# Pixel loads on ScalarE's queue, bias second among the loads, head norm by Ln, Exp and a Newton step

**Profile.** The page is one execution under the profiler, slowest core; times in us unless marked ns, Lnnn a source line. Parts: engine busy times, 40 slices in busy tenths (PEclk is TensorE's granted clock), DMA queues, the critical chain, the costliest instruction groups (busy, mean ns, idle before and its releaser), DMA issues.

```text
span 450.8 us, 10482 instructions
## 1 busy us (share of the span) xinstructions
PE 365.3 (81%) x3418; PEld 329.9 (73%) x3419; DVE 262.5 (58%) x662; ACT 205.9 (46%) x512; POOL 274.9 (61%) x384
## 2 busy tenths in 40 slices
PE   4789767789999898998998886639999999889600
PEld 4779767678878787886887675529999989878500
DVE  4467222545666566665667653486665467666457
ACT  4333222447766566665666651225444155444200
POOL 5476344404778778878778899428676056667700
PEclk9699967969999999999899998657999999999955
DMA  7322566255536642565430000096222444443077
GB/s 271 105 69 68 94 94 117 62 63 107 93 86 91 114 104 78 85 114 86 126 112 1 1 1 1 0 399 239 69 71 74 120 125 135 129 127 103 22 203 225
DMA packets 33344, 47.17 MB, mean 105 GB/s; under 512 B 4538, under 2 KB 26750, under 8 KB 32528
## 3 DMA queue, kind: packets, MB, share of 16 engines
q1 hardware_dynamic: 28432, 34.84, 33.5%
q0 software_dynamic: 4864, 11.71, 8.2%
HBM read 23.59 MB, written 15.34 MB: 86 GB/s over the span
## 4 chain that ended last, share of the span: by engine, by line
POOL 36%; PE 31%; issue 19%; DVE 8%; DMA 3%; SPq 2%; POOLq 1%; ACT 0%; DVEq 0%
PE bank L1067 16%; POOL rr L549 10%; PE pair L1067 5%; POOL on L526 4%; POOL x_l L495 4%; PE bank L1295 3%; POOL att L534 3%; POOL parts L508 3%; POOL sq L542 2%; PE bank L1259 2%; POOL wsh_l L592 2%; POOL hn2T_l L565 2%; POOL rs L503 2%; DMA xr<-xt 2%; DVE h L1057 2%
## 5 line engine op out<-in xcount | busy, mean ns | idle before, releaser
L1157 PE MATMUL pair<-vx,PT 113*113 113x128 f32 x512 | 69.5, 279 | 1.6 <-issue 1.6
L900 DVE TENSOR_REDUCE smax<-bank 128x8 f32<-128x392 f32 x64 | 36.1, 564 | 48.9 <-PE bank L1136 48.7
L1157 PEld LDWEIGHTS pair<-vx,PT 113*113 113x113 f32 x512 | 61.6, 180 | 2.8 <-issue 1.8
L631 POOL DMA_INDIRECT picked<-by,bid x40 | 39.5, 988 | 28.0 <-DVE by L1046 18.2
L723 ACT ACTIVATE PT<-bank 113x456 f32<-113x456 f32 x64 | 35.3, 552 | 41.1 <-PE bank L1146 40.1
L1146 PE MATMUL bank<-cs,Sm 114*113 114x114 f32 x256 | 41.9, 286 | 11.5 <-DVE Sm L908 11.5
L549 POOL TENSOR_TENSOR rr<-ms,half_neg 128x16 f32<-128x16 f32 x16 | 46.7, 2916 | 1.3
L1079 PE MATMUL bank<-wt_h,x_h 128*98 128x256 f32 x96 | 31.9, 333 | 17.8 <-POOL x_l L495 11.2
L611 POOL DMA_INDIRECT slots_x<-hn2x,slot_u x32 | 34.9, 1092 | 18.4 <-issue 9.1
L526 POOL TENSOR_TENSOR on<-raw,rz 128x256 f32<-128x256 f32 x32 | 20.1, 629 | 42.2 <-DVE rz L943 42.2
L495 POOL TENSOR_TENSOR x_l<-xr,x_h 128x588 fp32r<-128x588 f32 x16 | 24.9, 1556 | 31.5 <-ACT x_h L643 31.5
(11 more groups left out here) (178 smaller groups left out, 1114.6 us busy)
## 6 DMA issues: line engine op xcount, KB each, us to landing
slots_x<-pad POOLq DMA_DIRECT2D x8, 642.5 KB, 7.0
bx<-slots_x SPq DMA_DIRECT2D x40, 128.5 KB, 2.1
xr<-xt SPq DMA_DIRECT2D x16, 294.0 KB, 3.9
Qs<-parts SPq DMA_DIRECT2D x48, 98.0 KB
Ks<-parts SPq DMA_DIRECT2D x48, 98.0 KB
we_raw<-we SPq DMA_DIRECT2D x4, 1024.0 KB, 7.8
yt<-picked SPq DMA_DIRECT2D x16, 196.0 KB
we_d<-we SPq DMA_DIRECT2D x1, 2048.0 KB, 10.7
```

The lines of the kernel that those rows point to most:

```text
L631: G.indirect_dma_start(out=picked, out_offset=bass.IndirectOffsetOnAxis(ap=bid[q][:], axis=0), in_=by[q][:], in_offset=None, bounds_check= ...
L900: V.tensor_reduce(smax[u % 2][:], score_of(u), AX.X, ALU.max).then_inc(maxed, 1)
L1157: last = T.matmul(bank[4 + b][0:JT, m * 2 * VN:(m + 1) * 2 * VN].rearrange("p (j n) -> p j n", j=2), PT[b][:, m, 0:JT], vx[i % NVX][:, :, ...
```

**Old kernel.**

| | before |
|---|---|
| runs, us | 452.29, 452.35, 455.34 |
| profiled execution, us | 452.69 |
| its span on the core, us | 450.8 |
| mean granted TensorE clock | 0.907 |

**Reference program.**

```python
h = patches @ W.T + b                        # 1568 tokens x 768 -> 256
q, k, v = split(layernorm(h) @ w_attn)
att = softmax(causal(q @ k.T / 8))           # 2 maps for each of the 16 heads
att = att[:, :, 0] - lambda_full * att[:, :, 1]
out = att @ v                                # 16 heads x 16
rms = rsqrt(mean(out * out, axis=-1) + EPS)  # the head norm, EPS = 1e-5
out = (1.0 - LAMBDA_INIT) * (out * rms * gamma)
h = h + out @ w_proj
x2 = layernorm(h)
h = h + top2_experts(x2) + sigmoid(x2 @ Wsg.T) * shared_expert(x2)
```

**Patch.** The loads of pixel tiles 2 to 15 are issued by ScalarE, two tiles ahead in its own `step`, instead of by SyncE. The bias is loaded ahead of the attention weights and the constants and has a semaphore of its own. VectorE's `qk_rest` stands ahead of `norm`. The head norm's inverse root, one power on GpSimd (128x16), becomes: scaling and EPS on VectorE, Ln and Exp(-0.5 x) on ScalarE, and three small operations and a product on GpSimd (a Newton step without its factor 1/2, which goes into `wpg`).

```diff
@@ sync @@
             load_x(1)
+            sp.dma_start(bias[:], tb.broadcast_to([TT, D])).then_inc(bias_in, 16)
+            sp.dma_start(cs[:], cst).then_inc(cst_in, 16)
             sp.dma_start(war[:], wa).then_inc(wa_in, 16)
-            sp.dma_start(cs[:], cst).then_inc(cst_in, 16)
-            sp.dma_start(bias[:], tb.broadcast_to([TT, D])).then_inc(small_in, 16)
...
-            for i in range(2, 10):
-                load_x(i)
-            for d in range(4 * PARTS):
-                if d % 4 == 0:
-                    load_x(10 + d // 4)
-                stack(0, d)
-            for g in range(1, NGRP):
+            for g in range(NGRP):
                 for d in range(4 * PARTS):
                     stack(g, d)
@@ gpsimd @@
             def head_norm(t):
-                pool.wait_ge(ms_done, t + 1)
-                G.tensor_tensor(ms2[:], ms[:], eps_sq[:], ALU.add).then_inc(ms2_done, 1)
-                pool.wait_ge(ms2_done, t + 1)
+
+                pool.wait_ge(r0_done, t + 1)
+                G.tensor_tensor(nt1[:], r0[:], r0[:], ALU.mult).then_inc(newton, 1)
+                pool.wait_ge(newton, 4 * t + 1)
+                G.tensor_tensor(nt2[:], nt1[:], ms2[:], ALU.mult).then_inc(newton, 1)
+                pool.wait_ge(newton, 4 * t + 2)
+                G.tensor_tensor(nt3[:], three[:], nt2[:], ALU.subtract).then_inc(newton, 1)
+                pool.wait_ge(newton, 4 * t + 3)
                 need(pool, ao_done, t)
-                G.tensor_tensor(rr[:], ms2[:], half_neg[:], ALU.pow).then_inc(rr_done, 1)
-                pool.wait_ge(rr_done, t + 1)
+                G.tensor_tensor(rr[:], r0[:], nt3[:], ALU.mult).then_inc(newton, 1)
+                pool.wait_ge(newton, 4 * t + 4)
@@ scalar @@
+            def load_x(i):
+                act.wait_ge(x_lo, i - 1)
+                act.wait_ge(x_hi, i - 1)
+                act.dma_start(xr[i % 2][:].rearrange("p k t -> p (k t)"), xt[i * 128:(i + 1) * 128, :]).then_inc(x_in[i % 2], 16)
...
                 if 0 <= i - 3 < NT:
                     keep_hT(i - 3)
+                if i + 2 < NT:
+                    load_x(i + 2)
                 if i + 1 < NT:
                     split_x(i + 1)
...
                 if (n := product_at(u, 3)) is not None:
                     part_1(n)
+                if (t := tile_at(u, 9)) is not None:
+                    act.wait_ge(ms2_done, t + 1)
+                    A.activation(lnr[:], ms2[:], ACT.Ln).then_inc(ln_done, 1)
+                    act.wait_ge(ln_done, t + 1)
+                    need(act, newton, 4 * t)
+                    A.activation(r0[:], lnr[:], ACT.Exp, scale=-0.5).then_inc(r0_done, 1)
@@ vector @@
-                    V.tensor_scalar(wpg[:], wpr[:], gam_sb[:], 4.0 * (1.0 - LAMBDA_INIT), ALU.mult, ALU.mult).then_inc(wp_g, 1)
+                    V.tensor_scalar(wpg[:], wpr[:], gam_sb[:], (1.0 - LAMBDA_INIT) / 2, ALU.mult, ALU.mult).then_inc(wp_g, 1)
...
             def embed_out(i):
                 b = i % 2
-                dve.wait_ge(small_in, 64)
+                dve.wait_ge(bias_in, 16)
...
-                if 0 <= i - 1 < NT:
-                    norm(i - 1)
                 if i - 1 in QK_STEP:
                     n = QK_STEP[i - 1]
                     qk_rest(n, bank[n % 2])
+                if 0 <= i - 1 < NT:
+                    norm(i - 1)
...
                 if (t := tile_at(u, 8)) is not None:
                     dve.wait_ge(sq_done, t + 1)
-                    need(dve, ms2_done, t)
                     V.tensor_reduce(ms[:], sq[:], AX.X, ALU.add).then_inc(ms_done, 1)
+                    dve.wait_ge(ms_done, t + 1)
+                    need(dve, newton, 4 * t - 2)
+                    V.tensor_scalar(ms2[:], ms[:], 1.0 / 16.0, EPS, ALU.mult, ALU.add).then_inc(ms2_done, 1)
```

More of the change, by code:

```diff
@@ L185, in build @@
         pad = ea("pad", [128, ROW])
-        half_neg = ea("half_neg", [128, 2 * HP])
-        eps_sq = ea("eps_sq", [128, 2 * HP])
+        half_neg = ea("half_neg", [128, 1])
+        three = ea("three", [128, 2 * HP])
         eps_1 = ea("eps_1", [128, 1])
@@ L213, in build @@
         ms2 = ea("ms2", [128, 2 * HP])
+        lnr = ea("lnr", [128, 2 * HP])
+        r0 = ea("r0", [128, 2 * HP])
+        nt1 = ea("nt1", [128, 2 * HP])
+        nt2 = ea("nt2", [128, 2 * HP])
+        nt3 = ea("nt3", [128, 2 * HP])
         rr = ea("rr", [128, 2 * HP])
@@ L275, in build @@
         wp_in = sem("wp_in")
-        small_in = sem("small_in")
+        small_in, bias_in = sem("small_in"), sem("bias_in")
         x_in = [sem(f"x_in{n}") for n in range(2)]
@@ L296, in build @@
             sem(n) for n in ("raw_kept", "rz_done", "on_done", "att_done"))
-        sq_done, ms_done, ms2_done, rr_done = (sem(n) for n in ("sq_done", "ms_done", "ms2_done", "rr_done"))
+        sq_done, ms_done, ms2_done, ln_done, r0_done, newton = (
+            sem(n) for n in ("sq_done", "ms_done", "ms2_done", "ln_done", "r0_done", "newton"))
         ao_done, ao_turned, aT_hi, aT_lo, projected = (
@@ L395, in load_x @@
             def load_x(i):
-                need(sp, x_lo, i - 1)
-                need(sp, x_hi, i - 1)
                 sp.dma_start(xr[i % 2][:].rearrange("p k t -> p (k t)"), xt[i * 128:(i + 1) * 128, :]).then_inc(x_in[i % 2], 16)
@@ L480, in _ @@
             G.memset(half_neg[:], -0.5).then_inc(pool_init, 1)
-            G.memset(eps_sq[:], 16.0 * EPS).then_inc(pool_init, 1)
+            G.memset(three[:], 3.0).then_inc(pool_init, 1)
             G.memset(pad[:, 0:D], 0.0).then_inc(pool_init, 1)
@@ L502, in h_inverse_root @@
                 pool.wait_ge(h_var, i + 1)
-                G.tensor_tensor(rs1[b][:], ve1[b][:], half_neg[0:TT, 0:1], ALU.pow).then_inc(h_root, 1)
+                G.tensor_tensor(rs1[b][:], ve1[b][:], half_neg[0:TT, :], ALU.pow).then_inc(h_root, 1)
             def part_2(n):
@@ L559, in h2_inverse_root @@
                 pool.wait_ge(ve2_done, t + 1)
-                G.tensor_tensor(rs2[:], ve2[:], half_neg[0:TT, 0:1], ALU.pow).then_inc(rs2_done, 1)
+                G.tensor_tensor(rs2[:], ve2[:], half_neg[0:TT, :], ALU.pow).then_inc(rs2_done, 1)
             def h2_low(t):
@@ L824, in setup @@
                 if i == 1:
-                    dve.wait_ge(small_in, 64)
+                    dve.wait_ge(small_in, 48)
                     V.tensor_tensor(lamt[:], lam_sb[:, 0:2, :], lam_sb[:, 2:4, :], ALU.mult).then_inc(lam_a, 1)
```

**After the run.**

| | before | after |
|---|---|---|
| median, us | 453.85 (4 runs, 452.29 to 456.29) | 424.84 (4 runs, 422.19 to 426.78) |
| profiled execution, us | 452.69 | 426.78 |
| its span on the core, us | 450.8 | 424.9 |
| mean granted TensorE clock | 0.907 | 0.941 |

The account below looks back on a forecast made before the run. It took late pixel loads to limit embedding, and TensorE first, GpSimd's in-order program second, to limit attention. 452.4 - 7 (loads) - 12 (attention) = 433.4 us; it predicted 433.5 us, range 425 to 444.

Parts of the forecast that it names:

- embedding term: Embedding stage: pixel loads issued on ScalarE's queue save 7 us; the earlier bias adds about nothing.
- Most of that wait should go: Embedding: most of ScalarE's 27.7 us wait for pixel loads should vanish with loads issued two tiles ahead.
- Idle time of TensorE: Embedding, 30 to 90 us: the loads' gain is capped by the 11.8 us in which TensorE idles.
- attention term: Attention: GpSimd loses 2.0 us of work a tile, 32 us over 16 tiles; the path gets 12 us.
- two halves: Attention: 0.5 us a tile, 6 us for twelve steady tiles; 1.5 us for each of the last four, 6 us.
- The way by which the delay reached TensorE: Attention: through VectorE's 25.2 us of waits for the second inverse root, which stands behind the power on GpSimd.
- rival for a slower kernel: Attention: ScalarE, then GpSimd, wait in order; 16 tiles each lose over 2 us, about 460 us; slower by over 1%: 0.04.

**Why the prediction was wrong.**

The direction and the two stages were right; the size was not (433.5 us forecast, range 425 to 444, 424.84 us measured). The main cause of the 29 us is that three in-order programs, VectorE's, SyncE's and GpSimd's, were cleared of steps that held other engines back. With only the earlier bias and `qk_rest` (VectorE's cut of the rest of a query or key product) ahead of `norm` the kernel took 446.4 us (451.1 before, beside it), with the pixel loads on ScalarE as well 434.8 us, and with the head norm as well 424.8 us: shares of 3 to 5, about 12 and about 10 us. (The kernel before had medians of 451.1 to 453.9 us in the sets of runs compared, which is why the shares add up to less than 29.)

- **The embedding term was the step that failed.** The forecast took 7 us for the pixel loads, capped by the 11.8 us in which TensorE idled between 30 and 90 us, nothing for the bias, and never priced the order of `qk_rest`. The loads gave 11 us (435.8 us with them put back on SyncE alone; the last embedding product then starts at 83.1 us instead of 74.8), and bias and order together, not told apart, 3.3 to 4.7 us by themselves. Putting the order alone back cost 7.8 us (432.6 us), 5.0 us of it by the end of embedding. The row for it was in the trace before: `norm` waited 8.72 us for GpSimd's inverse root, behind a split that waited for pixels, and `qk_rest` stood behind `norm`.
- **"Most of that wait should go" was wrong although the gain came.** ScalarE waited for pixels 27.7 us before, 7.7 us of them in the first 20 us, ahead of all stack transfers (the DMAs that put the query and key parts in place), and 21.5 us after. What went was mainly the queueing of one load: that of tile 11 stood in SyncE's program behind four stack transfers that waited for their parts. It is issued 6.4 us earlier now and no longer waited for, and ScalarE's copy of that tile starts at 46.6 us, against 55.5 us before and 54.0 us with only the loads put back. With two buffers each landing stands in the tile's cycle, so a wait of 2.4 to 4.7 us stays for each of the last four tiles. The Trainium skill, "DMA: Bandwidth & Descriptors", section "Queues, rings and completion order", says that SyncE and ScalarE each own one row of rings on the same 16 DMA engines, and that each engine takes turns between rows, packet by packet. Whether this made the landings shorter is not shown: at the median a load landed in 8.8 us after the change and in 10.8 us before, but in 10.0 us with only the loads back on SyncE, and in 10.9 us on ScalarE's queue with `qk_rest` behind `norm` again.
- **Idle time of TensorE was not a cap.** Part of its busy time in that stage ran at the lower level, 1.2 GHz: after it had done nothing from 54 to 57 us, the granted clock was 0.50 from 57 to 63 us. After the change the clock is 1.00 from 42 to 75 us and the same products take 27.2 us instead of 32.1 us, so busy time shrank beside idle time; with loads, bias and order changed and the power kept, the last embedding product starts 13.3 us earlier, more than the 11.8 us. But the clock was not what gave the time: with the idle time filled by extra products it was 1.00 there too, and the kernel took 450.6 us against 451.2 us, where about 1 us of gain can be hidden in the added work.
- **The attention term was about right, its two halves less so.** Forecast 12 us, 6 in the steady part and 6 in the tail. With the power back alone the kernel took 434.8 us, 10 us more. In the traces, from the last embedding product to the last projection, four kernels with the power took on average 11.5 us longer than three without it: 7.6 us up to the last turn of scores and 3.9 us behind it. GpSimd was relieved of 2.0 us a tile, as forecast (2.9 us for the power and 0.2 us for the addition before, 1.2 us for four operations after), and about a third of those 32 us showed in the time. The first two traces alone would have given 14.7 us.
- **The way by which the delay reached TensorE was as forecast.** A power of which nothing uses the result, put behind the head norm's end, took the kernel to 450.3 us. So GpSimd's time counts, not the length of the head norm's path. That kernel is 15.5 us slower even than the one with the power inside the head norm; longer GpSimd work and a lower TensorE clock (0.906 against 0.935) go with it, and their shares stay open.
- **The rival for a slower kernel did not come about.** It had ScalarE, in order, waiting for VectorE's mean square ahead of its exponentials. ScalarE does wait for it ahead of the logarithm, 18.9 us in 16 waits, but its waits for the turned scores fell from 40.1 to 14.1 us, so most of it seems to lie in time in which it had waited anyway. The logarithm and the exponential take 0.22 us each, with 0.3 us between their starts. The Trainium skill, "ScalarE: Activation LUTs", section "Table sets: the hidden batching unit", says that the set `natural_log_exp_and_others` holds both functions; that fits the two starts, between which there is no room for more than 0.1 us of anything else.

**What to carry to other kernels.**

Before pricing a wait, write down what stands behind the waiting instruction in the same program: here an operation that needed no pixels stood behind one that waited for them through two other engines, and turning the two round was worth 5 to 8 us once the loads were issued elsewhere. A load with its data ready should not stand in a program behind transfers that wait for other engines: one such load was worth about 6 of the 8 us that the loads' place gave by the end of embedding. An engine that is 60% busy can still set the pace: 2 us a tile on GpSimd cost 0.6 to 0.7 us a tile. When the buffer is only double, the landing time is part of the loop. Idle time of the main engine is no bound for the gain where its clock has dropped, as busy time can shrink too.

**What the runs showed of the hardware.**

- A power on GpSimd took 2.91 us for 128x16 and 0.56 us for 98x1, where an addition or a product of 128x16 took 0.22 us. With other values the time was the same: 3 to the power of 3 took 2908 ns.
- A pixel load of 294 KB landed in 2.7 us at the best. While the stack transfers of 98 KB ran, the median of five was 7.3 to 10.9 us on ScalarE's queue and 10.0 to 11.4 us on SyncE's (four kernels each).
- With 18 extra products, 0.12 us apart, in each of five tiles the granted clock was 1.00 from 42 to 90 us, where it had fallen to 0.50 after idle time, and the kernel's time did not change (ratio 1.001).
